# A transformer block's expert-weight loads issued behind the first tile's probability writes, the second tile's band written ahead of a weight pack, and new step lists

**Trace summary.** The page is one execution under the profiler, slowest core; times in us unless marked ns, Lnnn a source line. Parts: engine busy times, 40 slices in busy tenths (PEclk is TensorE's granted clock), DMA queues, the critical chain, the costliest instruction groups (busy, mean ns, idle before and its releaser), DMA issues. The chain is left out here.

```text
span 133.2 us, 2904 instructions; the slowest of 8 cores (127.5 to 133.2 us)
## 1 busy us (share of the span) xinstructions
PE 118.1 (89%) x1010; PEld 99.8 (75%) x1010; DVE 76.8 (58%) x314; ACT 67.6 (51%) x199; POOL 34.0 (26%) x57
## 2 busy tenths in 40 slices
PE   7979999998891998975999999999999998989841
PEld 7968777777671986865999998999898766757520
DVE  5837379999933947422004224713820777979972
ACT  4047147999791792503301110022176997999650
POOL 8779600019400821000041000270000023042320
PEclk9999999999999599999999999999999999999985
DMA  4894575656994848638993000000000000000002
GB/s 116 176 320 145 132 138 203 155 148 145 246 353 96 250 89 149 242 82 194 335 341 135 0 5 2 0 2 0 5 0 0 0 5 0 2 2 5 0 0 79
DMA packets 8954, 14.31 MB, mean 107 GB/s; under 512 B 1804, under 2 KB 5132, under 8 KB 8940
## 3 DMA queue, kind: packets, MB, share of 16 engines
q1 hardware_dynamic: 8188, 12.23, 33.4%
q0 software_dynamic: 416, 1.45, 4.0%
q10 hardware_dynamic: 336, 0.45, 1.2%
HBM read 11.24 MB, written 2.87 MB: 106 GB/s over the span
## 5 line engine op out<-in xcount | busy, mean ns | idle before, releaser
L645 ACT ACTIVATE rel<-sm,mx 128x256 f32<-128x256 f32 (+1 forms) x48 | 24.4, 547 | 6.2 <-DVE mx L795 6.1
L795 DVE CUSTOM_DVE_ANT_0 sm<-PS,rel 128x256 f32<-128x256 f32 x32 | 18.0, 630 | 0.0
L494 POOL TENSOR_TENSOR rs<-rs,minus_half 128x1 f32<-128x1 f32 x10 | 5.9, 587 | 41.0 <-DVE rs L720 40.8
L947 PE MATMUL PS<-w,w_mem 128*128 128x128 f32 x128 | 15.7, 278 | 0.0
L947 PE MATMUL PS<-rel,w_mem 128*128 128x128 f32 x128 | 15.6, 278 | 0.0
L947 PEld LDWEIGHTS PS<-w,w_mem 128*128 128x128 f32 x128 | 14.9, 192 | 0.2
L947 PEld LDWEIGHTS PS<-rel,w_mem 128*128 128x128 f32 x128 | 14.9, 192 | 0.1
L1078 PE MATMUL PS<-const_mem,rel 128*128 128x128 f32 x80 | 13.5, 296 | 1.2 <-ACT rel L645 0.7
L795 DVE CUSTOM_DVE_ANT_0 sm<-PS,mask_add 128x256 f32<-128x256 f32 (+1 forms) x32 | 9.6, 352 | 6.8 <-issue 6.8
L588 ACT ACTIVATE wt<-PS 128x512 f32<-128x512 f32 (+1 forms) x21 | 11.3, 558 | 4.1 <-PE PS L1078 3.8
L1078 PEld LDWEIGHTS PS<-const_mem,rel 128*128 128x128 f32 x80 | 10.0, 166 | 3.8 <-issue 2.0
(11 more groups left out here) (175 smaller groups left out, 217.9 us busy)
## 6 DMA issues: line engine op xcount, KB each, us to landing
w_mem<-in_w SPq DMA_DIRECT2D x6, 512.0 KB, 6.6
w_mem<-in_w POOLq DMA_DIRECT2D x2, 512.0 KB, 8.4
wf_mem<-in_wf SPq DMA_DIRECT2D x1, 1024.0 KB, 11.4
band<-w_scr SPq DMA_DIRECT2D x4, 192.0 KB, 3.4
late_mem<-in_late SPq DMA_DIRECT2D x1, 768.0 KB, 12.3
rel<-e_scr SPq DMA_DIRECT2D x4, 158.0 KB, 3.5
w_scr<-w SPq DMA_DIRECT2D x8, 79.0 KB, 4.5
w_scr<-rel SPq DMA_DIRECT2D x8, 79.0 KB, 4.7
```

Of the source, the lines that this page charges most:

```text
L494: Gp.tensor_tensor(rs[:, n:n + 1], rs[:, n:n + 1], minus_half[:, :], ALU.pow).then_inc(rs_ready, 1)
L645: ins = A.activation(dst, sm[:, n % S_RING, i, 0:nk], ACT.Exp, bias=mx[:, a, h:h + 1], scale=-1.0, accum_out=sums[:, a, h:h + 1])
L795: ins = V.tensor_tensor_reduce(out=sm[:, n % S_RING, i, 0:nk], in0=bank(n % S_RING)[:, i * S:i * S + nk], in1=added, scale=1.0, scalar=3.0 ...
L947: ins = TE.matmul(dst, lhsT, rhs, start=i == 0, stop=i == len(pairs) - 1, **kw)
```

**Timings so far.**

| | before |
|---|---|
| median of 3 runs | 135.16 us (134.9 to 135.49) |
| the profiled execution's own time | 134.96 us |
| its span, slowest core (core 5) | 133.2 us |
| spans of the 8 cores | 127.5 to 133.2 us |
| TensorE matmul busy | 118.1 us (89%) |
| VectorE busy | 76.8 us (58%) |
| ScalarE busy | 67.6 us (51%) |
| GpSimd busy | 34.0 us (26%) |
| moved by DMA | 14.31 MB |
| VectorE waiting for `band` (core 5) | 7.8 us in 2 waits |

**Reference program.**

```python
x = x + L0_xattn(layernorm(x), ctx, ctx, Wq, bq, Wk, bk, Wv, bv, Wo, bo, rel_k_table, rel_v_table)
x = x + L0_ffn(layernorm(x), W_router, W1, b1, Wo, bo, ln_gamma, ln_beta)
x = x + L1_xattn(layernorm(x), ctx, ctx, mask, Wq, Wk, Wv, Wout, b_out, 1)
x = x + L1_ffn(layernorm(x), weight)                       # ternary weight, 8-bit activation

def L0_xattn(...):                                          # 16 heads of 16, S = 256
    ids = clip(k - q, -16, 16) + 16
    logits = einsum('bhqd,bhkd->bhqk', q, k) + einsum('bhqd,qkd->bhqk', q, rel_k_table[ids])
    w = softmax(logits)
    x = einsum('bhqk,bhkd->bhqd', w, v) + einsum('bhqk,qkd->bhqd', w, rel_v_table[ids])
    return x @ Wo.T + bo

def L0_ffn(...):                                            # 4 experts, 256 -> 1024 -> 256
    expert_idx = argmax(x @ W_router)
    h = gelu(einsum('th,ehi->tei', x, W1) + b1)
    y = einsum('te,tei->ti', one_hot(expert_idx), h) @ Wo + bo + x
    return layer_norm(y) * ln_gamma + ln_beta
```

**Modification.** GpSimd's two expert sections, the first part of the late weights and a row of biases are issued after the four plus four writes of the first tile's probabilities have landed (`w_written[0]`, `w_written[1]`), the weights and the row ahead of the experts; before, they were issued when the `rel` windows had landed. On SyncE both writes and both reads of the first tile come first, then two sections (2 and 3), the mask, the cut biases, the second tile's first write, two sections (4 and 5), the second tile's other transfers, and the last two sections (6 and 7). The band of the second tile is written to `e_scr[1]` before pack "v" (`wk1`, `wv1`, 512 KB) is loaded. The three step lists are new, with one added matmul into a bank that is free (`heat 7`), and the second attention's scores are computed side by side in other groups.

```diff
--- before.py
+++ after.py
@@ -53,7 +53,7 @@
 CENTRED_AT = 26
 FREE_BANK = 2
 WIDE = (BIT_EPS / 127.0) ** 2
-PARTS_LOADED = (2, 3, 3, 4, 6, 8)
+PARTS_LOADED = (2, 4, 6, 8)
 EXPERTS_BY_POOL = PARTS_LOADED[0]
 WAIT_FOR_QUERIES = 1
@@ -117,30 +117,30 @@
 PE_ORDER = steps("""
-    scores 0, keys0 1, scores 2, values0 0, probs_T 0, scores 4, probs_T 1, probs_T 2, scores 6, keys1 0, scores 8, values1 0, probs_T 3, scores 10,
-    weigh 0, inverse 0, probs_T 4, probs_T 5, probs_T 6, probs_T 7, scores 13, weigh 1, inverse 1, probs_T 8, band_T 0, probs_T 9, probs_T 10, rel_v 0,
-    probs_T 11, out0 0, inverse 2, weigh 2, probs_T 12, probs_T 13, ffn_in 0, router 0, probs_T 14, probs_T 15, experts 0, weigh 3, inverse 3, up 0,
-    band_T 1, up 1, rel_v 1, up 2, up 3, out0 1, up 4, up 5, ffn_in 1, up 6, up 7, router 1, down 0, experts 1, down 1, up 8, up 9, up 10, l1_in 0,
-    up 11, l1_q 0, up 12, scores 16, up 13, up 14, up 15, down 2, scores 19, probs_T 16, down 3, probs_T 17, probs_T 18, probs_T 19, scores 22, weigh 4,
-    inverse 4, l1_in 1, probs_T 20, l1_q 1, probs_T 21, probs_T 22, scores 24, probs_T 23, inverse 5, scores 26, weigh 5, probs_T 24, scores 29,
-    probs_T 25, probs_T 26, probs_T 27, out1 0, inverse 6, probs_T 28, probs_T 29, weigh 6, probs_T 30, probs_T 31, inverse 7, weigh 7, out1 1, bit_T 0,
-    bit 0, bit_T 1, bit 1
+    scores 0, keys0 1, scores 2, values0 0, scores 4, probs_T 0, probs_T 1, scores 6, keys1 0, scores 8, values1 0, probs_T 2, probs_T 3, scores 10,
+    inverse 0, probs_T 4, heat 7, probs_T 5, probs_T 6, weigh 0, probs_T 7, scores 13, band_T 0, inverse 1, probs_T 8, weigh 1, probs_T 9, probs_T 10,
+    rel_v 0, probs_T 11, out0 0, weigh 2, inverse 2, probs_T 12, probs_T 13, ffn_in 0, router 0, probs_T 14, probs_T 15, experts 0, weigh 3, inverse 3,
+    up 0, band_T 1, up 1, up 2, rel_v 1, up 3, out0 1, up 4, up 5, ffn_in 1, up 6, up 7, router 1, down 0, experts 1, down 1, up 8, up 9, up 10, l1_in 0,
+    up 11, l1_q 0, up 12, scores 16, up 13, up 14, up 15, probs_T 16, scores 19, down 2, down 3, probs_T 17, probs_T 18, probs_T 19, inverse 4,
+    scores 22, weigh 4, probs_T 20, l1_in 1, l1_q 1, probs_T 21, probs_T 22, scores 24, scores 25, probs_T 23, scores 27, inverse 5, probs_T 24, weigh 5,
+    scores 29, probs_T 25, probs_T 26, probs_T 27, out1 0, inverse 6, probs_T 28, weigh 6, probs_T 29, probs_T 30, probs_T 31, inverse 7, weigh 7,
+    out1 1, bit_T 0, bit 0, bit_T 1, bit 1
 """)
 DVE_ORDER = steps("""
-    scores 0, keys0 1, scores 1, scores 2, scores 3, probs_T 0, scores 4, scores 5, scores 6, scores 7, values0 0, probs_T 2, scores 8, scores 9,
-    probs_T 3, sums 0, scores 10, sums 1, inverse 0, scores 11, scores 12, probs_T 6, unload 0, band_T 0, unload 1, inverse 1, scores 13, scores 14,
-    scores 15, rel_v 0, probs_T 11, sums 2, out0 0, ffn_stats 0, inverse 2, sums 3, ffn_in 0, unload 2, router 0, experts 0, inverse 3, band_T 1,
-    unload 3, rel_v 1, out0 1, ffn_stats 1, ffn_in 1, router 1, experts 1, ffn_out 0, l1_stats 0, l1_in 0, l1_q 0, scores 16, scores 17, scores 18,
-    scores 19, scores 20, scores 21, ffn_out 1, l1_stats 1, sums 4, l1_in 1, scores 22, scores 23, inverse 4, l1_q 1, unload 4, sums 5, scores 24,
-    scores 25, probs_T 23, inverse 5, scores 26, scores 27, scores 28, probs_T 24, unload 5, probs_T 25, probs_T 26, scores 29, scores 30, sums 6,
-    scores 31, inverse 6, probs_T 28, probs_T 29, out1 0, sums 7, unload 6, x3_stats 0, inverse 7, unload 7, quantise 0, out1 1, x3_stats 1, bit_T 0,
-    quantise 1, bit_T 1, finish 0, finish 1
+    scores 0, scores 1, keys0 1, scores 2, scores 3, scores 4, scores 5, scores 6, scores 7, probs_T 0, values0 0, scores 8, scores 9, sums 0, probs_T 2,
+    probs_T 3, inverse 0, scores 10, scores 11, scores 12, unload 0, band_T 0, sums 1, probs_T 6, inverse 1, scores 13, unload 1, scores 14, scores 15,
+    sums 2, rel_v 0, probs_T 11, out0 0, ffn_stats 0, inverse 2, unload 2, ffn_in 0, sums 3, router 0, experts 0, band_T 1, inverse 3, unload 3, rel_v 1,
+    out0 1, ffn_stats 1, ffn_in 1, router 1, experts 1, ffn_out 0, l1_stats 0, l1_in 0, l1_q 0, scores 16, scores 17, scores 18, scores 19, scores 20,
+    scores 21, sums 4, ffn_out 1, l1_stats 1, l1_in 1, inverse 4, scores 22, scores 23, l1_q 1, sums 5, scores 24, scores 25, probs_T 23, unload 4,
+    inverse 5, scores 26, scores 27, scores 28, unload 5, probs_T 24, probs_T 25, scores 29, probs_T 26, scores 30, sums 6, scores 31, inverse 6,
+    probs_T 28, out1 0, unload 6, probs_T 29, sums 7, x3_stats 0, inverse 7, unload 7, quantise 0, out1 1, x3_stats 1, bit_T 0, quantise 1, bit_T 1,
+    finish 0, finish 1
 """)
 ACT_ORDER = steps("""
-    scores 0, scores 1, scores 2, scores 3, probs_T 1, scores 4, scores 5, scores 6, scores 7, scores 8, scores 9, keys1 0, scores 10, probs_T 4,
-    probs_T 5, values1 0, probs_T 7, scores 11, scores 12, probs_T 8, band_T 0, probs_T 9, probs_T 10, scores 13, scores 14, scores 15, probs_T 12,
-    ffn_in 0, probs_T 13, probs_T 14, probs_T 15, band_T 1, gelu 0, ffn_in 1, gelu 1, l1_in 0, scores 16, gelu 2, gelu 3, scores 17, scores 18,
-    scores 19, probs_T 16, probs_T 17, probs_T 18, probs_T 19, scores 20, scores 21, l1_in 1, scores 22, probs_T 20, scores 23, probs_T 21, probs_T 22,
+    scores 0, scores 1, scores 2, scores 3, scores 4, scores 5, scores 6, scores 7, probs_T 1, keys1 0, scores 8, scores 9, values1 0, probs_T 4,
+    probs_T 5, scores 10, scores 11, probs_T 7, band_T 0, probs_T 8, scores 12, probs_T 9, probs_T 10, scores 13, scores 14, scores 15, probs_T 12,
+    ffn_in 0, probs_T 13, probs_T 14, probs_T 15, band_T 1, ffn_in 1, gelu 0, gelu 1, l1_in 0, scores 16, scores 17, scores 18, gelu 2, probs_T 16,
+    gelu 3, scores 19, probs_T 17, probs_T 18, probs_T 19, scores 20, scores 21, l1_in 1, probs_T 20, scores 22, scores 23, probs_T 21, probs_T 22,
     scores 24, scores 25, scores 26, scores 27, scores 28, probs_T 27, scores 29, scores 30, scores 31, probs_T 30, probs_T 31
 """)
 POOL_ORDER = steps("""
@@ -151,7 +151,7 @@
 NORM_ORDER = [0, 1] + [T * NORM_KIND[step] + t for step, t in DVE_ORDER if step in NORM_KIND]
-SIDE_BY_SIDE = {0: 2, 2: 2, 4: 2, 6: 2, 8: 2, 10: 3, 13: 3, 16: 3, 19: 3, 22: 2, 24: 2, 26: 3, 29: 3}
+SIDE_BY_SIDE = {0: 2, 2: 2, 4: 2, 6: 2, 8: 2, 10: 3, 13: 3, 16: 3, 19: 3, 22: 2, 24: 1, 25: 2, 27: 2, 29: 3}
 def norm_count(n):
@@ -421,10 +421,10 @@
                 for g, queries, keys in windows(0, 0):
                     if g < RG // 2:
                         sp.dma_start(rel0[queries, half, keys, :].rearrange("p k h -> p (k h)"), window(e_scr[0], g, half, 1)).then_inc(rel_loaded[half], 16)
-            load_pack("v")
             sp.wait_ge(band_copied, 2 * C)
             sp.wait_ge(tail_made, 2 * C)
             sp.dma_start(skewed(e_scr[1]), band[:, 1, :, :, :].rearrange("p o j h -> p o (j h)")).then_inc(band_written[2], 16)
+            load_pack("v")
             sp.wait_ge(zeros_made, 3)
             sp.wait_ge(rel1_zeroed, 1)
             sp.wait_ge(scr_zeroed[1], 16)
@@ -450,28 +450,26 @@
                 for section in range(PARTS_LOADED[slot], PARTS_LOADED[slot + 1]):
                     load_expert(sp, section % E, section // E)
             write_probs(0)
+            write_probs(1)
+            read_band(0)
+            read_band(1)
             for half in range(2):
                 sp.wait_ge(k0_ready[half], 1)
             sp.wait_ge(q0_ready, 2)
             sp.wait_ge(pool_consts, 2)
             load_experts(0)
-            write_probs(1)
-            read_band(0)
-            load_experts(1)
-            read_band(1)
             for m in range(T):
                 sp.dma_start(mask_u8[:, m, :], tile(mask, m)).then_inc(mask_loaded, 16)
-            load_experts(2)
-            write_probs(2)
             sp.wait_ge(b1_zeroed, 1)
             for i in range(PARTS):
                 sp.wait_ge(b1_split, 2 * i + 1)
                 sp.dma_start(b1_parts[ROWS * i:ROWS * i + E, :], b1_cut[:, i, :]).then_inc(b1_ready, 16)
+            write_probs(2)
+            load_experts(1)
             read_band(2)
-            load_experts(3)
             write_probs(3)
             read_band(3)
-            load_experts(4)
+            load_experts(2)
             sp.dma_start(rows[:, 1:, :].rearrange("p r d -> p (r d)"), rows_in[D:].partition_broadcast(P)).then_inc(rows_loaded[1], 16)
             sp.wait_ge(v0_psum, 1)
             sp.wait_ge(k1_psum, 1)
@@ -521,12 +519,6 @@
                              setup("of_head_v").unsqueeze(1).unsqueeze(3).broadcast_to([P, 3, H8, DK]), ALU.mult).then_inc(pool_consts, 1)
             Gp.tensor_tensor(mxv[:, :, :].rearrange("p g (h d) -> p g h d", h=H8), setup("mxv_plus").rearrange("p (g d) -> p g d", g=G).unsqueeze(2).broadcast_to([P, G, H8, DK]),
                              setup("of_head_x").rearrange("p (g h) -> p g h", g=G).unsqueeze(3).broadcast_to([P, G, H8, DK]), ALU.mult).then_inc(pool_consts, 1)
```

(12 more changed lines are left out.)

**Effect.** Run time went up by 0.63%.

The changed kernel takes 135.42 us (median of 20 runs, 134.67 to 136.89), the kernel before 135.48 us in its 20 (133.53 to 143.75). The ratio after to before is 1.0063, 95% interval 1.0033 to 1.0092: 0.6% slower. It leaves disturbed runs out, of which the kernel before had more; so it lies above 1 though the medians agree. The forecast was 130.4 us.

The account below looks back on a forecast made before the run. The slowest core sets the end and, where the change acts, waits for a transfer, not arithmetic. Gains of 2.0 (first band), 1.3 (clock) and 1.3 (second band) sum to 4.6 us, giving 130.4 us, range 128.0 to 134.0.

Parts of the forecast that it names:

- the first tile's band: Band there near 37.5 to 38 us instead of 42.2; 2.0 of TensorE's 2.94 us wait saved.
- the second tile's band: Its 1.84 us stop of TensorE mostly goes, with two expert sections instead of four behind the last write: 1.3 us.
- the clock: Granted clock of 0.66 between 42 and 46 us, after the first band's idling, should vanish: 1.3 us.
- that little could be lost afterwards: Rest of the kernel passes the gain on: core 7, clock 0.989 against 0.970, ends at 127.5 us against 133.2.
- the way to the other side: 2.4 MB of loads starting together at 34 us idle TensorE 5 us later on: 136.5 us; slower by over 0.5%: 0.07.
- the lists only keep step: The new step lists only keep step with the moved transfers; no gain of their own was counted.
- the second tile's band written ahead of a pack: Moving this band ahead of a pack's load was claimed to be worth nothing by itself.

**Why the prediction was wrong.**

**The cause of the measured outcome.** The change took away the first tile's band wait and put TensorE 5.9 us ahead at the first output projection (slowest core before against slowest core after). By starting the expert sections together and ahead of small transfers, it made a new wait of 5.1 to 8.1 us on every core right behind it: the mask took 12.2 to 13.5 us to land on the slowest core instead of 3 (9.4 to 14.1 over the eight), GpSimd, which takes its list in order, came late to the addition of the output bias, and TensorE stood idle 6.9 us (4.5 to 7.5 by core) and then worked at a granted clock of 0.50 for 7 us more. Two runs show this. With GpSimd's bias addition put before the mask's arithmetic, and not one transfer changed, the kernel took 133.5 us, ratio 0.982 to the kernel before against the changed kernel's 1.006. With the mask, the cut biases and the second tile's first write and read put ahead of all of SyncE's expert sections it took 131.93 us, ratio 0.975. Two sets of small transfers were held up at once, the mask and the second tile's first write, and the largest gain came with both freed: with the mask alone ahead, the time stayed at 135.49 us, because the second tile's band then stopped TensorE for 5.9 us on the slowest core.

**Right: the first tile's band.** The forecast was that its reads would stand together, that the band would come near 37.5 to 38 us, and that TensorE's 2.94 us would shrink to 0.9. TensorE took it up at 36.8 us and no engine waited for the transfer. Up to the first output projection the forecast gain was 3.3 us (2.0 for this wait and 1.3 for the clock behind it); the lead there was 5.9 us, so this part was sized too small.

**Right by luck: the second tile's band.** The forecast was that its stop of 1.84 us mostly goes, as two expert sections instead of four stand behind the last write. The stop did vanish, but the reason given for it is not in the change: in both kernels sections 6 and 7 stand behind the second tile's last write, and 4 and 5 ahead of it. The last read of this band was issued 3.2 us earlier, before and then after:

```profile
56.83 0.34 SPq L447 DMA_DIRECT2D band<-w_scr  x1
```

```profile
53.63 0.34 SPq L447 DMA_DIRECT2D band<-w_scr  x1
```

And TensorE came to it 3.5 us later, at 62.96 instead of the 59.44 at which its stop began before. For a TensorE that had kept its lead the band would still have been late: with the mask alone ahead of the expert sections, where TensorE asked for it at 52.9 us, it cost 5.9 us. What decided was what stood before the writes. Two expert sections and the cut biases kept SyncE until 41.5 us, with the data ready some 5 us earlier.

**Wrong: the clock.** The 1.3 us that the low clock had cost between 42 and 46 us were to vanish. The clock did stay at 1.00 there. It fell later and for longer, behind a longer idle time that began at 45.9 us. Every core now has it, with mean clocks of 0.945 to 0.965 against 0.960 to 0.989. In the kernel before only five of the eight had a granted clock of 0.50 to 0.66 between 42 and 46 us; the other three stayed at 1.00 behind band waits of much the same length (1.55 to 3.23 us, against 2.44 to 3.13), and they are the three shortest, 127.5 to 129.1 us. The gain from the clock could reach only the five. After the longer wait of the changed kernel all eight have a stretch at 0.50. With TensorE kept busy through the wait by 26 matmuls whose results nothing reads the clock stayed at 1.00, and although they held TensorE some 5.5 us longer than the wait did, the kernel took only 2.1 us more, so the low clock is worth an estimated 3 us; with 14 of them the median core's span fell by 1.8 us, while the kernel's time did not change beyond its spread (134.16 to 136.68 us).

**Wrong: that little could be lost afterwards.** This is the step that failed: the forecast took 4.6 us of gain to pass through to the end, and nothing of it arrived. It was argued from one core of the kernel before that ended 5.7 us earlier at a higher clock. That core had the same order of transfers as the others, so it said what a gain in compute is worth with those transfers, and nothing on transfers in another order. The profile had the warning. GpSimd waited 8.6 us for the mask in the kernel before as well, and its bias addition (L550) was ready at 47.4 us, 2.7 us before VectorE (L856) used it:

```profile
43.74 1.50 POOL L542 TENSOR_SCALAR mask_add<-mask_u 128x512 f32<-128x512 uint8 x1 [8.64 <-DMA mask_u<-in_mask]
...
46.13 1.27 POOL L550 TENSOR_TENSOR X<-X,rows 128x512 f32<-128x512 f32 x1
...
50.09 0.42 DVE L856 TENSOR_TENSOR X<-PS,X 128x256 f32<-128x256 f32 x1
```

With a lead of 5.9 us for TensorE that slack was gone; a mask landing as late as before, at 43.7 us, would have cost an estimated 3 us by itself. The prediction named the delayed mask, second writes and weights as the way to the other side, with 5 us of idle time and 136.5 us, and gave slower only 0.07. Idle time came at the size it named, 4.5 to 7.5 us by core. It laid this to 2.4 MB starting together, while the runs show orders: GpSimd's own, and that of the transfers on SyncE. The weight was wrong too: the landing times of small transfers behind 512 KB loads were in the trace. In the kernel before, the first tile's first four 79 KB writes and then the next four, behind the expert loads, landed in

```profile
DMA to landing us min/median/max: 2.0/2.2/3.0
```

```profile
DMA to landing us min/median/max: 6.0/7.1/7.8
```

and the new order puts the mask behind such loads.

The Trainium skill, in "DMA: Bandwidth & Descriptors", section "Queues, rings and completion order", says that on each DMA engine descriptors are consumed in ring order. The traces agree for the most part: 32 KB behind two 512 KB sections of the same issuer landed after 9.4 to 14.1 us on the eight cores, and after 2.5 to 4.7 us on five of them when they stood ahead; on the other three one of the two still took 8.8 to 9.0 us, and no run here shows why. In its section "Issuing engines are not separate DMA queues" the page says that starting transfers from several engines saves only the time to initiate them, as all run on the same 16 DMA engines. The traces agree in part: with all of SyncE's sections put behind it, the second tile's first write was still down only 4.9 us after its last issue while GpSimd's loads were moving; in the kernel before, the fastest of the 79 KB writes landed in 2.0 us.

**Not contradicted: the lists only keep step.** With the old lists and the mask ahead the kernel took 136.79 us, 1.0% above the same with the new lists by the times and 1.3% by the ratios, intervals overlapping. A small gain of the new lists is not ruled out. That the second tile's band written ahead of a pack is worth nothing by itself was not run alone. The trace shows its readback issued 2.0 us earlier (20.81 us, before 22.79) and no wait for it in either kernel.

**What to carry to other kernels.**

When loads are moved out of the way of one small transfer, list every small transfer that now stands behind them, and for each the first instruction of the critical engine that needs it, through in-order engines such as GpSimd. Compare its landing with the time at which that instruction will run after the gain, not before it: slack shrinks by the gain. And free all late transfers in one experiment as well as one by one: where two waits stand one behind the other, one repair can leave the time of the slowest core as it was (135.49 us against 135.42) although the median core gains 1.8 us.

**What the runs showed of the hardware.**

An issue can hold its sequencer for long. The three issues of cut biases, 8 KB each, took 0.54 to 0.74 us in the kernel before. Behind two expert sections on SyncE, with two of GpSimd's under way, the longest of the three took 4.24 us in the changed kernel (1.5 to 5.0 by core) and 6.88 us with the mask ahead (1.7 to 6.9). Put ahead of SyncE's sections again, with GpSimd's loads as they were, they took 0.54 to 0.74 us on every core:

```profile
L469 SPq DMA_DIRECT2D b_parts<-b_cut x3: 536/559/742, 43.6 to 45.0; - x3
```

```profile
L466 SPq DMA_DIRECT2D b_parts<-b_cut x3: 740/1632/6881, 33.6 to 36.1; - x3
```

```profile
L461 SPq DMA_DIRECT2D b_parts<-b_cut x3: 538/559/741, 32.9 to 34.3; - x3
```

(ns min/median/max, first and last start in us; the kernel before, the run with the mask ahead, and the run with all the small transfers ahead.) Everything behind a long issue on SyncE, whose data were ready, waited as well. I had counted on queued loads to delay a transfer's landing, and not the issuing of the next one.
